# Q and K rows through a DRAM scratch, octet by octet, with the logarithm rows on ScalarE's queue

**Trace summary.** How to read it: one execution, slowest core, us unless ns; L and a number is a source line. 1 busy time by engine, 2 the same in 40 slices (tenths; PEclk the granted TensorE clock), 3 DMA queues, 4 the chain that set the end, 5 groups by cost and what they waited for, 6 DMA issues and landing times.

```text
span 556.4 us, 10465 instructions
## 1 busy us (share of the span) xinstructions
PE 505.6 (91%) x3376; PEld 381.1 (68%) x3376; DVE 409.6 (74%) x1317; ACT 309.7 (56%) x936; POOL 283.5 (51%) x548
## 2 busy tenths in 40 slices
PE   3885678989989998999999899998999999999996
PEld 2652236757767686777777677775786788788884
DVE  6649577986688798878978995898978554745443
ACT  2139796438557677783786578576686612212110
POOL 8528351644456555465754446665545534434442
PEclk9987576979989999999999899999999999999999
DMA  8786530220021002113000130220000000000000
GB/s 245 150 100 111 192 109 2 59 57 1 25 66 27 21 3 75 39 26 92 21 3 0 47 90 3 58 60 1 20 3 2 2 0 20 1 20 0 2 19 20
DMA packets 39095, 24.91 MB, mean 45 GB/s; under 512 B 6272, under 2 KB 37760, under 8 KB 39040
## 3 DMA queue, kind: packets, MB, share of 16 engines
q1 hardware_dynamic: 35872, 21.30, 15.0%
q0 software_dynamic: 1440, 2.16, 1.5%
q10 hardware_dynamic: 1728, 0.79, 1.3%
HBM read 9.22 MB, written 2.10 MB: 20 GB/s over the span
## 4 chain that ended last, share of the span: by engine, by line
PE 51%; DVE 23%; ACT 7%; SPq 6%; issue 5%; POOL 3%; DMA 3%; ACTq 1%; POOLq 0%; DVEq 0%
PE ps L1179 9%; PE ps L1192 9%; PE ps L1102 6%; PE ps L1212 5%; DVE ps L875 5%; PE ps L1081 4%; PE ps L1204 3%; PE ps L1036 3%; PE ps L1205 3%; ACT prob L710 3%; ACT ps L688 2%; SPq L456 2%; PE ps L1124 2%; SPq L503 2%; PE ps L1063 2%
## 5 line engine op out<-in xcount | busy, mean ns | idle before, releaser
L688 ACT ACTIVATE ps<-ps,shift 128x256 f32<-128x256 f32 (+3 forms) x256 | 128.9, 512 | 44.8 <-DVE shift L875 44.0
L875 DVE CUSTOM_DVE_ANT_0 ps<-ps,masks 128x256 f32<-128x256 f32 (+3 forms) x256 | 119.3, 514 | 14.5 <-PE ps L1065 12.2
L710 ACT ACTIVATE prob<-ps 128x512 f32<-128x512 f32 x160 | 83.9, 626 | 13.3 <-PE ps L1081 13.3
L1192 PE MATMUL ps<-um,b 128*128 128x256 f32 x320 | 85.2, 390 | 3.3 <-DVE act L960 3.1
L1179 PE MATMUL ps<-h2T,w 128*128 128x256 f32 x352 | 85.1, 383 | 0.2 <-ACT ps L688 0.2
L633 POOL TENSOR_TENSOR gsum<-act,pickWT 128x256 f32<-128x256 f32 (+1 forms) x48 | 38.0, 792 | 90.8 <-DVE act L960 90.3
L948 DVE SCALAR_TENSOR_TENSOR sil<-sil,ps 128x256 f32<-128x256 f32 (+1 forms) x96 | 39.8, 416 | 55.2 <-ACT sil L765 30.8
L1179 PEld LDWEIGHTS ps<-h2T,w 128*128 128x128 f32 x352 | 64.4, 190 | 10.8 <-issue 1.4
L885 DVE TENSOR_SCALAR prob<-prob 128x1536 f32<-128x1536 f32 (+1 forms) x48 | 52.6, 1107 | 24.9 <-POOL prob L607 16.8
L607 POOL TENSOR_SCALAR_AFFINE_SELECT prob<-prob 128x512 f32<-128x512 f32 x64 | 45.5, 729 | 49.6 <-ACT prob L710 49.5
L1192 PEld LDWEIGHTS ps<-um,b 128*128 128x128 f32 x320 | 57.9, 192 | 13.1 <-DVE um L941 2.4
(11 more groups left out here) (150 smaller groups left out, 888.6 us busy)
## 6 DMA issues: line engine op xcount, KB each, us to landing
QA<-qk_p SPq DMA_DIRECT2D x96, 64.0 KB, 2.6
KA<-qk_p SPq DMA_DIRECT2D x84, 64.0 KB, 2.6
result<-xs SPq DMA_DIRECT2D x8, 256.0 KB, 2.1
xs<-in_x SPq DMA_DIRECT2D x1, 1536.0 KB, 8.3
w<-in_w13T SPq DMA_DIRECT2D x1, 1408.0 KB, 7.4
prob<-in_wmod POOLq DMA_DIRECT2D x1, 1024.0 KB, 10.1
KA<-qk_p ACTq DMA_DIRECT2D x12, 64.0 KB, 6.0
QA<-lse_t SPq DMA_DIRECT2D x48, 4.0 KB, 1.7
```

The costliest lines, as they stand in the source:

```text
L688: last = activation(scores, scores, ACT.Exp, scale=-1.0, bias=shift[:, s % 2, h, blk % 2:blk % 2 + 1], accum_out=zsum[:, s % 2, h, blk % 2 ...
L710: activation(prob_of(s, g)[:, at * 512:(at + 1) * 512], bank_of("p2", s, i), ACT.Exp).then_inc(sem["p2_exp"], 1)
L875: last = nc.vector.tensor_tensor_reduce(out=scores, in0=scores, in1=qmask[:, S - wide:S], scale=-1.0, scalar=3.3e38, op0=ALU.add, op1=ALU. ...
L1192: last = mm(dst[:, j * HS:(j + 1) * HS], b13[:, c0 + j * P:c0 + (j + 1) * P], um[:, s % 2, 2 * slot + j, :], start=False, stop=True, skip_ ...
```

**Starting point.**

| | before |
|---|---|
| time, median of 3 runs | 557.37 us (554.91 to 557.46) |
| the profiled execution: its time, its span | 558.21 us, 556.4 us |
| TensorE busy | 505.6 us, 91% of the span |
| VectorE, ScalarE, GpSimd busy | 409.6, 309.7, 283.5 us |
| DMA packets, bytes | 39095, 24.91 MB; 37760 of them under 2 KB |
| Q and K row transfers, SyncE | 96 and 84 issues of 64 KB, 2.6 us to landing |
| K row transfers, ScalarE | 12 issues of 64 KB, 6.0 us to landing |
| logarithm row transfers, SyncE | 48 issues of 4 KB, 1.7 us to landing |

**Computes.**

```
mod = silu(c) @ wmod                      # sa, ca, ga, sb, cb, gb; the gates ga, gb kept away from 0
h = layernorm(x) * (1 + ca) + sa
q, k, v = split(h @ in_proj.T + bias)     # 16 heads of 16
scores = q @ k.T * SCALE + (j - i) * slope[head];  -inf above the diagonal
attn = maximum(softmax(scores), 1e-10)
x = x + ga * (attn @ v @ out_w.T + out_b)
h = layernorm(x) * (1 + cb) + sb
w = softmax over the top 2 of h @ gate_w
for each expert e:
    a1, a3 = h @ w1.T + 2 * h @ A1.T @ B1.T, h @ w3.T + 2 * h @ A3.T @ B3.T
    act = silu(a1) * a3
    out += w[:, e] * (act @ w2.T + 2 * act @ A2.T @ B2.T)
x = x + gb * out
```

**Patch.** Parts of Q and K are written to a scratch in DRAM, one transfer for a tile of an octet, and rows are read from there, several parts in one transfer where the runs allow. In the first stage the second octet's rows are read only once the first octet's have landed; K's parts of that stage are written and read by ScalarE. A stage's `qk_p` is free for the next once its parts are written. The logarithm rows are one transfer for each octet, issued by ScalarE. The zeroing of `V`, `w2` and `a2` on GpSimd, the loads of V's weights, small tensors and LoRA weights on SyncE come later. The scheduler's aims and shifts differ.

```diff
@@ timetable()
-        FIRST, PACE_A, FIRST_F, PACE_F, AHEAD = 24.3, (15.0, 25.2), 76.0, 9.72, 23.6
+        FIRST, PACE_A, FIRST_F, PACE_F, AHEAD = 26.8, (15.0, 25.2), 76.0, 9.72, 23.1
         (SHIFT: some thirty steps moved by 1 to 8 us, new entries for others)
-        step("sp", "load", 1, cost=1.5, aim=12, lag=6.0)
+        step("sp", "load", 1, cost=2.4, aim=FIRST - 3, after=[("regroup", 0, 1)], lag=6.0)
-                step("act", "hi", ..., after=[("qk", s, n), s and ("regroup", s - 1, n), s == 1 and ("regroup_k", n)])
+                step("act", "hi", ..., after=[("qk", s, n), s and ("write", s - 1, n), s == 1 and ("write_k", n)])
-                step("sp", "lrow", s, k, cost=1.6, aim=aim, after=[("lcopy", s, k)])
+                step("act", "lrow", s, k, cost=0.75, aim=aim, after=[("lcopy", s, k)], lag=2.0)
@@
+        scratch = nc.dram_tensor("qk_scratch", (NQK, 2, 3, P, HS), BF16, kind="Internal").ap()
@@ rows_of_keys
-            for row, part in enumerate(PARTS_K):
-                queue.dma_start(KA[row * DH:(row + 1) * DH, keys_of(s // 2, s % 2), n * HK:(n + 1) * HK, :],
-                                qk_p[:, KT + n, part, :]).then_inc(sem[f"{landed}_{n}"], 16)
+            for row, many in K_RUNS:
+                queue.dma_start(KA[row * DH:(row + many) * DH, keys_of(s // 2, s % 2), n * HK:(n + 1) * HK, :],
+                                scratch[KT + n, s % 2, 0:many].rearrange("c (d h) q -> (c d) h q", d=DH)).then_inc(sem[f"{landed}_{n}"], 16)
@@ SyncE
+                elif kind == "write":
+                    s, n = key
+                    need("qk_split", 2 * s + n + 1)
+                    need(f"rows_landed_{n}", rows_landed(s - 2))
+                    for t in PAIRS[n][:1 if s == 0 else 2]:
+                        sp.dma_start(scratch[t, s % 2].rearrange("c p q -> p c q"), qk_p[:, t]).then_inc(sem[f"parts_out_{n}"], 16)
                 elif kind == "regroup":
-                    need("qk_split", 2 * s + n + 1)
+                    if s == 0 and n == 1:
+                        need("rows_landed_0", rows_landed(0))
+                        sp.wait_ge(sem["first_keys_landed_0"], 16 * len(K_RUNS))
+                    sp.wait_ge(sem[f"parts_out_{n}"], 16 + 32 * s)
                     ...
-                    for row, part in enumerate(PARTS_Q):
-                        sp.dma_start(QA[row * DH:(row + 1) * DH, s % 2, n * HK:(n + 1) * HK, :],
-                                     qk_p[:, n, part, :]).then_inc(sem[f"rows_landed_{n}"], 16)
+                    for row, many, part in Q_RUNS:
+                        for i in range(many):
+                            sp.dma_start(QA[(row + i) * DH:(row + i + 1) * DH, s % 2, heads, :],
+                                         scratch[n, s % 2, part].rearrange("(d h) q -> d h q", d=DH)).then_inc(sem[f"rows_landed_{n}"], 16)
-                elif kind == "lrow":        # three transfers of lse_t on SyncE
@@ GpSimd: the five memsets moved behind the loads of constants and the scaling of wqkv
@@ ScalarE
+                elif kind == "write_k":
+                    n, = key
+                    need("qk_split", n + 1)
+                    act.dma_start(scratch[KT + n, 0].rearrange("c p q -> p c q"), qk_p[:, KT + n]).then_inc(sem[f"keys_out_{n}"], 16)
                 elif kind == "regroup_k":
-                    need("qk_split", n + 1)
+                    act.wait_ge(sem[f"keys_out_{n}"], 16)
+                    if n == 1:
+                        act.wait_ge(sem["rows_landed_0"], rows_landed(0))
+                        act.wait_ge(sem["first_keys_landed_0"], 16 * len(K_RUNS))
                     rows_of_keys(act, 0, n, "first_keys_landed")
+                elif kind == "lrow":
+                    s, k = key
+                    need("lse_evac", octet(s, k))
+                    act.dma_start(QA[R_NORM:R_NORM + 3, s % 2, k * HK:(k + 1) * HK, :], lse_t[:]).then_inc(sem["lse_landed"], 16)
```

More of the change, by code:

```diff
@@ L119, in adaln_block @@
     K_RUNS = ((0, 3), (3, 2), (5, 1))
-    PARTS_Q = [part for _, many, part in Q_RUNS for _ in range(many)]
-    PARTS_K = [part for _, many in K_RUNS for part in range(many)]
+    Q_DMAS = sum(many for _, many, _ in Q_RUNS)
     def p1_units(u, g):
@@ L165, in rows_landed @@
     def rows_landed(s):
-        return 16 * (len(PARTS_Q) * (s + 1) + len(PARTS_K) * s)
+        return 16 * (Q_DMAS * (s + 1) + len(K_RUNS) * s)
     def octet(s, k):
@@ L176, in timetable @@
     def timetable():
-        FIRST, PACE_A, FIRST_F, PACE_F, AHEAD = 24.3, (15.0, 25.2), 76.0, 9.72, 23.6
-        SHIFT = dict(down_t=19, share=10, p2=-4, h1T=7, down_o=14, lse=-6, hi=-4, xhat2=-1, max=-1, pickT=5, h2=1, lora0=1, u=12, lcopy=-2, log=19, v=4, v_sb=-4, x1=-1, pick=-1, gw1=2, split=16, um1=2, lora1=4, qk=-2, exp2=-9, g1=-2, t1=-4, att=-6, t0=-2, weigh=4, s1=-14, lrow=-16, mask=-4, floor=1, logit=-1, regroup=-2, write=8, gw0=4, top=3, exp1=1, xhat1=4)
+        FIRST, PACE_A, FIRST_F, PACE_F, AHEAD = 26.8, (15.0, 25.2), 76.0, 9.72, 23.1
+        SHIFT = dict(down_t=19, share=10, p2=-12, h1T=7, down_o=18, lse=-7, hi=-4, xhat2=3, max=-1, pickT=3, h2=1, lora0=1, u=12, lcopy=-2, log=19, v=4, v_sb=-4, x1=-5, pick=-1, gw1=2, split=16, um1=2, lora1=4, exp2=-9, g1=-2, att=-6, t0=-2, weigh=2, s1=-14, lrow=-15, mask=-4, floor=2, logit=-1, regroup=6, write=8, gw0=4, top=3, xhat1=3, s0=2, pv=1, lset=-8, floor_d=-4, h1=1)
         t = Timetable(8, SHIFT)
         step = t.step
-        t.arrivals = {("in", n): at for n, at in dict(x=4.5, x2=8.5, wqkv=12.5, wmod=7.2, wmod_rest=17.0, rows=14.0).items()}
+        t.arrivals = {("in", n): at for n, at in dict(x=3.7, x2=8.5, wqkv=12.9, wmod=7.2, wmod_rest=17.0, rows=14.0).items()}
         start = [FIRST]
@@ L186, in timetable @@
             start.append(start[-1] + PACE_A[o // 2 % 2])
-        step("pe", "mod", 0, cost=4.5, aim=0, after=[("in", "wmod")], take=True)
+        step("pe", "mod", 0, cost=3.6, aim=0, after=[("in", "wmod")], take=True)
         step("dve", "modt", 0, cost=0.4, aim=1, after=[("mod", 0)], gives=("mod", 0))
@@ L207, in timetable @@
             step("act", "seed1", n, cost=0.15, aim=aim, after=[("stat", n)])
-            step("dve", "rstd1", n, cost=1.7, aim=aim, after=[("seed1", n)])
+            step("dve", "rstd1", n, cost=1.7, aim=aim, after=[("seed1", n), n == 1 and ("modt", 0)])
         for s in range(NST):
@@ L221, in timetable @@
                 step("pe", "qk", s, n, cost=1.75, aim=ahead + n, after=[("h1", s), ("in", "wqkv")], take=True)
-                step("act", "hi", s, n, cost=0.75, aim=ahead + n, after=[("qk", s, n), s and ("regroup", s - 1, n), s == 1 and ("regroup_k", n)])
+                step("act", "hi", s, n, cost=0.75, aim=ahead + n, after=[("qk", s, n), s and ("write", s - 1, n), s == 1 and ("write_k", n)])
                 step("dve", "split", s, n, cost=1.8, aim=ahead + n, after=[("hi", s, n)], gives=("qk", s, n))
                 if s == 0:
-                    step("act", "regroup_k", n, cost=3.0, aim=ahead + n, after=[("split", s, n)], lag=3.0)
-                step("sp", "regroup", s, n, cost=3.0 if s == 0 else 6.0, aim=ahead + n, after=[("split", s, n), s > 1 and ("p2", s - 2, N2[u] * (n + 1) // 2 - 1)], lag=3.0)
+                    step("act", "write_k", n, cost=0.8, aim=ahead + n, after=[("split", s, n)], lag=2.5)
+                step("sp", "write", s, n, cost=0.8 if s == 0 else 1.6, aim=ahead + n, after=[("split", s, n), s > 1 and ("regroup", s - 2, n)], lag=2.5)
+                if s == 0:
+                    step("act", "regroup_k", n, cost=2.0, aim=ahead + n, after=[("write_k", n), n and ("regroup", 0, 0), n and ("regroup_k", 0)], lag=3.0)
+                step("sp", "regroup", s, n, cost=4.0 if s == 0 else 6.0, aim=ahead + n, after=[("write", s, n), s == 0 and n and ("regroup", 0, 0), s == 0 and n and ("regroup_k", 0), s > 1 and ("p2", s - 2, N2[u] * (n + 1) // 2 - 1)], lag=4.0)
         for b in range(B):
@@ L229, in timetable @@
                 aim = start[4 * b + 1] if b else FIRST + 2 + j
-                step("pe", "v", b, j, cost=1.75, aim=aim, after=[("h1", 2 * b + j), ("in", "wqkv")], take=True)
+                step("pe", "v", b, j, cost=1.75, aim=aim, after=[("h1", 2 * b + j), ("load", 1)], take=True)
                 step("dve", "v_sb", b, j, cost=0.9, aim=aim, after=[("v", b, j), b and ("pv", 2 * b - 1, NG - 1)], gives=("v", b, j))
@@ L283, in timetable @@
             step("act", "h2", s, cost=0.75, aim=aim, after=[("h2T", s), ("modt", 1), s > 1 and ("lora1", NFT * (s - 1) - 1)], gives=("h2T", s))
-            step("pe", "logit", s, cost=1.75, aim=aim, after=[("h2", s), s or ("load", 1)], take=True)
-            step("pe", "u", s, cost=1.75, aim=aim, after=[("h2", s), s or ("load", 1)], take=True)
+            step("pe", "logit", s, cost=1.75, aim=aim, after=[("h2", s), s or ("load", 3)], take=True)
+            step("pe", "u", s, cost=1.75, aim=aim, after=[("h2", s), s or ("load", 3)], take=True)
```

(46 more changed lines are left out.)

**Estimate beforehand.** It took queues to bound the opening and TensorE the kernel from 90 us on; 6.5 plus 3 less 1.5 gave 8 us, 7 kept for ScalarE's saturation, so 557.4 less 7 is about 550 us, range 543 to 558.

**Outcome.** Run time went up by 1.3%.

| | before | after |
|---|---|---|
| time, median | 557.41 us (4 runs) | 564.27 us (564.13 to 564.59, 4 runs) |
| ratio to before | 1 | 1.0129 (95% interval 1.0093 to 1.0165) |
| span of the profiled execution | 556.4 us | 562.3 us |
| first scores matmul | 39.32 us | 38.98 us |
| transpose of the first logarithm rows | 54.77 us | 62.68 us |

The change made the kernel slower by 1.3%. The starts of the output projection, before and then after, stand in the timeline as

The account below looks back on a forecast made before the run.

Parts of the forecast that it names:

- From 90 us on TensorE limits: From 90 us on TensorE bounds the kernel, busy 94.69 of 100 us in 150 to 250 us; gains need that stage earlier.
- Freeing ScalarE of its key issues brings the scores 3 us forward: Opening: whole-row reads and few K issues free ScalarE's 7.44 us block of key transfers; scores start 3 us earlier.
- The logarithm rows on ScalarE's queue bring the second pass to 58 to 59 us: Opening: rows leave SyncE's queue and land in some 2.5 us, so the second pass comes 6 to 7 us sooner.
- One issue of about 0.75 us per octet costs ScalarE 1.5 us where it is full: ScalarE, full in 45 to 60 us: two added issues cost 1.5 us; 12 us over 16 octets is off the path.
- The other side: ScalarE's in-order waits delay hT and exponentials; reordered steady stage loses half a microsecond per octet: 562 us; slower, chance 0.13.
- the first half of this mechanism: ScalarE waits in order for scratch writes and octet 0's landing, holding up the hT and exponentials it feeds.
- The second half: The reordered steady stage loses about half a microsecond per octet.
- the prediction's sum: At the second pass: 6.5 plus 3 less 1.5 is 8 us forward, of which 7 us was kept.

**Why the prediction was wrong.**

It forecast 550 us, 7 us faster, and 564.27 us was measured, 6.9 us slower. The main cause is a group of loads that the prediction left out of its sum, above all that of the output bias. The change moves it behind rows of the second stage on SyncE; it was issued at 46.29 us, GpSimd had the gates that the bias multiplies at 39.67 us and waited for the load until 49.94, and the first logarithm, behind it in GpSimd's order, came at 57.26 instead of 48.94 us. With the four loads of that group put back early and all else left as changed, the kernel took 556.96 us, 1.0028 of before, instead of 1.0129; with the bias alone made late in the old kernel, it took 560.46 us, 1.0068 of before. How much of the first figure belongs to the other three loads is not shown.

- *From 90 us on TensorE limits, so the opening's gain or loss reaches the end.* Right in its use: in 150 to 250 us it was busy 95.74 of 100 us after, and putting the loads back moved the first output projection by 3.9 us and the end by 5.4.
- *Freeing ScalarE of its key issues brings the scores 3 us forward.* The block did shrink, but hT of the second stage came 1.1 us sooner and the first scores 0.3. The zeroing on GpSimd, a term that the prediction does not have, now ran across VectorE's layer norm of the second stage, and the first stage's hT, whose modulation VectorE makes behind it, came at 15.85 instead of 13.98 us. The step itself was sound: with the zeroing alone put back early the first scores came at 33.93 us, 5.4 sooner than before, and with the loads put back too at 36.73, 2.6 sooner.
- *The logarithm rows on ScalarE's queue bring the second pass to 58 to 59 us.* This is the step that failed, twice. It took the rows to be ready as early as before, whereas their transpose went from 54.77 to 62.68 us. And it took SyncE's order for the whole delay, with a landing of some 2.5 us; issued by ScalarE at 63.28 us the rows needed 6.96 us, in a stretch in which the loads of weights and x kept the DMA engines full all the same (their mean busy share was 1.09 in 63 to 70 us). That these loads made the rows slow was not tested by itself. With the loads back early they were issued at 56.53 us and the second pass began at 64.04, 1.1 us sooner than before, not 6 to 7.
- *One issue of about 0.75 us per octet costs ScalarE 1.5 us where it is full.* The size was right in the median (0.74 us), though the first one took 1.36; but that stretch was no longer full: ScalarE was busy 9.24 of the 15 us from 45 to 60, waiting behind GpSimd.
- *The other side: ScalarE waits for scratch and landing, the steady stage loses half a microsecond per octet, 562 us.* Near in time, but not by the first half of this mechanism: ScalarE's key issues did wait for a scratch write of 3.62 us, yet hT of the second stage, behind them, was still 1.1 us sooner than before, and ScalarE's long wait, 5.76 us, ended with GpSimd's logarithm. The second half is open: the new order given alone to the old kernel lost 6.3 us behind the opening, 0.4 us for each of 16 octets, but in the change it is not parted from the rest.

The span accounts for it so, in one profiled execution of each kernel. From before to after it grew by 5.9 us: 2.6 to the first output projection (86.60 to 89.20) and 3.3 behind it (469.8 to 473.1). With the four loads put back it was 3.9 us shorter in the first part and 1.5 in the second. With the LoRA loads and the zeroing put back as well, the second pass began at 61.63 us, 3.5 us sooner than before and not the 8 of the prediction's sum, the first output projection came 4.2 us sooner than before, and the part behind it took 470.5 us. The time was 556.08 us, 0.9996 of before (0.9963 to 1.0030), a gain of about 2 us at most. The gain that the change could give was thus smaller than forecast even without the late loads; whether something behind the opening takes back a part of it stays open, as single executions of the old kernel alone spread from 553.1 to 559.9 us. The new order of steps, given alone to the old kernel, cost 6.3 us behind the opening and ended at 1.0127 of before; but the old order under the new transfers, with loads and zeroing early, took 573.63 us, so this is no separate cost that could be taken off.

**What to carry to other kernels.**

When a change moves loads later "out of the way", follow each one to the step that waits for it, then along that engine's order to what stands behind: here 128 KB for a side computation held up the softmax. Moving a small urgent transfer to another engine's queue takes away the issuing engine's order, not the load on the DMA engines: here the rows still took 6.96 us to land. And a hand-set order is fitted to one set of transfers; a change of either needs both to be looked at together, to the end of the span and not only at its opening.

**What the runs showed of the hardware.**

The 12 KB of logarithm rows, before three transfers of 4 KB with a median of 1.7 us to landing and 4.5 us at most, took 6.96 us on ScalarE's queue in 63 to 70 us, while the DMA share of that stretch was 1.09 and 335 GB/s moved. The Trainium skill, "DMA: Bandwidth & Descriptors", section "Issuing engines are not separate DMA queues", says that transfers of all issuing engines run on the same 16 DMA engines, so that only the issue time is saved; the trace agrees.

The second pass's first 16 matmuls took 1.49 us after, at the clock's upper level of 2.4 GHz, and 2.97 us before, at 1.2 GHz; the granted clock was 1.00 in 70 to 77 us after, and 0.50 in 65 to 68 us before. After, 5.77 us of V's projection ran in unbroken order from 63.24 us, shortly ahead of them; before, V's projection ran earlier and TensorE had waited 3.39 us for the rows. This fits with a second pass that began 5.2 us late and was 2.6 us late at the output projection; no run tested it by itself.
